# A Householder tridiagonalisation step with its signs, tail sum and B update formed otherwise

### What is the reference?

```python
deg = jnp.sum(A, axis=0) + jnp.sum(A, axis=1) - jnp.diagonal(A)
d_inv_sqrt = jnp.where(deg > 0, jax.lax.rsqrt(deg), 0.0)
L = jnp.diag(deg) - A
L_norm = d_inv_sqrt[:, None] * L * d_inv_sqrt[None, :]
_, U = jnp.linalg.eigh(L_norm)
agg = jnp.einsum('mn,bnd->bmd', U.T, features)
h = jax.nn.relu(agg @ W1 + b1)
out = h @ W2 + b2
return jnp.einsum('nm,bmd->bnd', U, out)
```

### What was edited?

The sign of the pivot comes from a comparison on VectorE instead of ScalarE's Sign; the tail's sum of squares moves from VectorE to ScalarE; y is dotted with the row before its pivot is replaced, and the dot product corrected by a column operation; the reciprocals of most steps are taken in one operation behind the loop; B is updated by one VectorE operation, behind the dot product with Q of the next step, instead of by ScalarE and GpSimd. B is held four times as large, and constants follow.

```diff
@@ -286,21 +285,14 @@
             for k in range(NSTEP):
                 q = k + 1
                 act.wait_ge(x_ready, k + 1)
-                act.activation(junk_a[:, q:N], xrow[k % 2][:, q:N], ACT.Square, accum_out=sumsq[:, :]).then_inc(sumsq_done, 1)
-                if k > 0 and k % RESCALE == 0:
-                    act.wait_ge(gamma_set, k // RESCALE)
-                act.activation(sgn[:, :], inv_gam[:, k:k + 1], ACT.Sign, scale=ZERO, bias=xrow[k % 2][:, q:q + 1])\
-                    .then_inc(sgn_done, 1)
+                act.activation(junk_a[:, q:N], xrow[k % 2][:, q:N], ACT.Square, scale=0.5, accum_out=sumsq[:, :])\
+                    .then_inc(sumsq_done, 1)
+                act.activation(junk_t[:, q + 1:N], xrow[k % 2][:, q + 1:N], ACT.Square, scale=0.5, accum_out=tail[:, :])\
+                    .then_inc(tail_done, 1)
                 if k in evacuate_at:
                     take_up(*evacuate_at[k])
                 if k in weight_at:
                     take_weight(weight_at[k])
-                act.wait_ge(factor_B_ready, k + 1)
-                if k > 0:
-                    act.wait_ge(B_updated, k)
-                act.activation(terms_B[:, q:N], xrow[k % 2][:, q:N], ACT.Copy, scale=upd[:, 0:1]).then_inc(terms_B_done, 1)
...
@@ -411,11 +403,8 @@
             for k in range(NSTEP):
-                q = k + 1
                 pool.wait_ge(sumsq_done, k + 1)
                 pool.tensor_tensor(norm[:, :], sumsq[:, :], half_col[:, :], ALU.pow).then_inc(norm_done, 1)
-                pool.wait_ge(terms_B_done, k + 1)
-                pool.tensor_tensor(BQ[:, 0, q:N], BQ[:, 0, q:N], terms_B[:, q:N], ALU.add).then_inc(B_updated, 1)
...
@@ -561,9 +550,9 @@
             for k in range(NSTEP):
                 q = k + 1
                 z = 2 if k % RESCALE == RESCALE - 1 else 1
+                pe.wait_ge(w_ready, k + 1)
                 if k > 0:
                     pe.wait_ge(B_updated, k)
-                pe.wait_ge(w_ready, k + 1)
                 pe.matmul(bank_y[k % 2][:, q:N], prod[:, z:z + 1].broadcast_to([N, N]), BQ[:, 0, q:N], start=True, stop=True)\
                     .then_inc(y_done, 1)
...
             def update_Q(x_q, k):
+                v.wait_ge(upd_ready, k + 1)
                 return own(v.scalar_tensor_tensor(Q[:, k + 1:N], x_q, upd[:, 1:2], Q[:, k + 1:N], ALU.mult, ALU.add))
+            def update_B(x_q, k):
+                v.scalar_tensor_tensor(Bm[:, k + 1:N], x_q, upd[:, 0:1], Bm[:, k + 1:N], ALU.mult, ALU.add)\
+                    .then_inc(B_updated, 1)
             for k in range(NSTEP):
                 q = k + 1
@@ -802,75 +796,74 @@
                 rescale = k % RESCALE == RESCALE - 1
                 gamma = gam_rep[:, k:k + 1]
                 beta = beta_big if rescale else inv_gam[:, k + 1:k + 2]
+                none = NONE * (SCALE if k < RESCALE else SCALE ** 3)
+                at_zt = 0
                 if k > 0:
-                    v.wait_ge(hh_own, at_upd)
-                    at_Q = update_Q(before, k - 1)
+                    at_zt = update_Q(before, k - 1)
                 if rescale:
-                    at_Q = own(v.reciprocal(gamma, inv_gam[:, k:k + 1]))
+                    at_zt = own(v.reciprocal(gamma, inv_gam[:, k:k + 1]))
                 elif k > 0 and k % RESCALE == 0:
-                    v.tensor_tensor(inv_gam[:, k:k + 1], beta_big, gam_rep[:, k - 1:k], ALU.mult).then_inc(gamma_set, 1)
+                    at_zt = own(v.tensor_scalar(inv_gam[:, k:k + 1], beta_big, gam_rep[:, k - 1:k], SCALE, ALU.mult, ALU.mult))
                 v.wait_ge(x_ready, k + 1)
-                at_tail = own(v.scalar_tensor_tensor(AU[:, q + 1:N], row[:, q + 1:N], 1.0, row[:, q + 1:N], ALU.mult, ALU.mult,
-                                                     accum_out=tail[:, :]))
+                if at_zt > 0:
+                    v.wait_ge(hh_own, at_zt)
+                z = 2 if rescale else 1
+                v.scalar_tensor_tensor(zt[:, q:N], Q[:, q:N], gamma if rescale else 1.0 / SCALE, x_q, ALU.mult, ALU.mult,
+                                       accum_out=prod[:, z:z + 1]).then_inc(w_ready, 1)
                 if k > 0:
-                    v.wait_ge(hh_own, at_Q)
-                z = 2 if rescale else 1
-                v.scalar_tensor_tensor(zt[:, q:N], Q[:, q:N], gamma if rescale else 1.0, x_q, ALU.mult, ALU.mult,
-                                       accum_out=prod[:, z:z + 1]).then_inc(w_ready, 1)
-                v.wait_ge(hh_own, at_tail)
-                at_alone = own(v.tensor_scalar(alone, tail[:, :], NONE, 2.0, ALU.is_le, ALU.mult))
+                    update_B(before, k - 1)
+                at_g = own(v.scalar_tensor_tensor(at_least, inv_gam[:, k:k + 1], -SCALE * ZERO, pivot, ALU.mult, ALU.is_le))
                 if k > 0:
                     v.wait_ge(B_updated, k)
-                own(v.scalar_tensor_tensor(dxs[:, q:N], Bm[:, q:N], 1.0, x_q, ALU.mult, ALU.mult, accum_out=prod[:, 0:1]))
-                v.wait_ge(hh_own, at_alone)
-                at_turned = own(v.scalar_tensor_tensor(turned, alone, -1.0, pivot, ALU.add, ALU.mult))
+                at_prod = own(v.scalar_tensor_tensor(dxs[:, q:N], Bm[:, q:N], 1.0 / SCALE, x_q, ALU.mult, ALU.mult,
+                                                     accum_out=prod[:, 0:1]))
+                v.wait_ge(hh_own, at_g)
+                at_half = own(v.scalar_tensor_tensor(half_turned, at_least, -0.5, pivot, ALU.add, ALU.mult))
+                v.wait_ge(tail_done, k + 1)
+                at_flipped = own(v.scalar_tensor_tensor(flipped, tail[:, :], none, at_least, ALU.is_le, ALU.is_equal))
+                v.wait_ge(hh_own, at_half)
+                at_half = own(v.scalar_tensor_tensor(half_turned, tail[:, :], none, half_turned, ALU.is_gt, ALU.mult))
                 if rescale:
                     v.wait_ge(w_ready, k + 1)
-                    own(v.tensor_tensor(prod[:, 1:2], prod[:, 2:3], inv_gam[:, k:k + 1], ALU.mult))
-                else:
-                    v.reciprocal(gamma, inv_gam[:, k:k + 1])
-                v.wait_ge(hh_own, at_turned)
-                v.wait_ge(sgn_done, k + 1)
-                at_neg_pivot = own(v.tensor_tensor(neg_pivot, turned, sgn[:, :], ALU.mult))
-                at_sgn = own(v.scalar_tensor_tensor(neg_sgn, alone, -1.0, sgn[:, :], ALU.add, ALU.mult))
-                v.wait_ge(hh_own, at_neg_pivot)
+                    at_prod = own(v.tensor_scalar(prod[:, 1:2], prod[:, 2:3], inv_gam[:, k:k + 1], 1.0 / SCALE,
+                                                  ALU.mult, ALU.mult))
+                v.wait_ge(y_done, k + 1)
+                at_xy = own(v.scalar_tensor_tensor(junk_v[:, q:N], y, 1.0 / SCALE, x_q, ALU.mult, ALU.mult, accum_out=xy))
                 v.wait_ge(norm_done, k + 1)
-                at_neg_v = own(v.tensor_tensor(neg_v, neg_pivot, norm[:, :], ALU.subtract))
-                v.wait_ge(hh_own, at_sgn)
-                at_beta = own(v.tensor_tensor(beta, norm[:, :], neg_sgn, ALU.mult))
-                v.wait_ge(hh_own, at_neg_v)
-                at_beta_v = own(v.scalar_tensor_tensor(beta_v, neg_v, -1e-18, norm[:, :], ALU.add, ALU.mult))
-                v.wait_ge(hh_own, at_beta)
-                at_v = own(v.tensor_tensor(pivot, pivot, beta, ALU.subtract))
-                own(v.tensor_tensor(shifted, BQ[:, :, q], beta.broadcast_to([N, 2]), ALU.mult))
-                v.wait_ge(hh_own, at_beta_v)
-                at_c = own(v.reciprocal(c, beta_v))
-                v.wait_ge(hh_own, at_v)
-                v.wait_ge(y_done, k + 1)
-                at_vy = own(v.scalar_tensor_tensor(junk_v[:, q:N], y, 1.0, x_q, ALU.mult, ALU.mult, accum_out=vy))
-                v.wait_ge(hh_own, at_c)
-                v.scalar_tensor_tensor(upd[:, 0:1], prod[:, 0:1], shifted[:, 0:1], c, ALU.subtract, ALU.mult)\
-                    .then_inc(factor_B_ready, 1)
-                v.wait_ge(hh_own, at_vy)
-                at_step_y = own(v.tensor_tensor(step_y, vy, c, ALU.mult))
-                at_upd = own(v.scalar_tensor_tensor(upd[:, 1:2], prod[:, 1:2], shifted[:, 1:2], c, ALU.subtract, ALU.mult))
-                v.wait_ge(hh_own, at_step_y)
+                v.wait_ge(hh_own, max(at_half, at_flipped))
+                at_norm_v = own(v.scalar_tensor_tensor(quarter_norm_v, norm[:, :], half_turned, sumsq[:, :], ALU.mult, ALU.add))
+                at_beta = own(v.scalar_tensor_tensor(beta, flipped, -0.5, norm[:, :], ALU.add, ALU.mult))
+                v.wait_ge(hh_own, at_norm_v)
+                at_c = own(v.reciprocal(c, quarter_norm_v))
+                v.wait_ge(hh_own, max(at_beta, at_xy, at_prod))
+                at_vy = own(v.scalar_tensor_tensor(neg_vy, y[:, 0:1], beta, xy, ALU.mult, ALU.subtract))
+                at_v = own(v.scalar_tensor_tensor(pivot, beta, -SCALE, pivot, ALU.mult, ALU.add))
+                at_diff = own(v.scalar_tensor_tensor(diff, BQ[:, :, q], beta, prod[:, 0:2], ALU.mult, ALU.subtract))
```

(46 more changed lines are left out.)

### What does the profiler show before the change?

The page is one execution under the profiler, slowest core; times in us unless marked ns, Lnnn a source line. Parts: engine busy times, 40 slices in busy tenths (PEclk is TensorE's granted clock), DMA queues, the critical chain, the costliest instruction groups (busy, mean ns, idle before and its releaser), DMA issues.

```text
span 523.7 us, 7772 instructions; the slowest of 8 cores (519.5 to 523.7 us)
## 1 busy us (share of the span) xinstructions
PE 234.0 (45%) x964; PEld 185.4 (35%) x964; DVE 479.1 (91%) x4057; ACT 176.5 (34%) x663; POOL 172.4 (33%) x357
## 2 busy tenths in 40 slices
PE   2334444454433343342222224307779500269984
PEld 1223333333322233232222223106669400156974
DVE  5999999999999999999999999997999999984456
ACT  2343344333434444433333332503544400004233
POOL 5333333333333434343333332302665400012301
PEclk9999999999999999999999999756998955559887
DMA  7300000000000000000000000000000000000001
GB/s 189 84 1 1 1 3 1 1 1 1 1 2 1 1 1 1 1 3 1 1 1 1 1 1 1 0 1 1 2 0 1 1 1 1 0 1 0 1 1 41
DMA packets 5159, 4.57 MB, mean 9 GB/s; under 512 B 466, under 2 KB 4084, under 8 KB 5108
## 3 DMA queue, kind: packets, MB, share of 16 engines
q1 hardware_dynamic: 5108, 4.08, 3.1%
HBM read 3.56 MB, written 0.52 MB: 8 GB/s over the span
## 4 chain that ended last, share of the span: by engine, by line
DVE 81%; PE 8%; issue 4%; POOL 4%; ACT 2%; DVEq 0%; POOLq 0%; ACTq 0%
DVE AU L814 5%; DVE xrow L859 4%; DVE BQ L794 4%; DVE zt L819 4%; DVE terms L998 4%; DVE hc L839 3%; DVE upd L853 3%; DVE hc L848 3%; DVE junk_v L851 3%; DVE hc L843 3%; DVE upd L857 3%; PE bank L658 3%; DVE polys L1003 3%; DVE dxs L825 3%; POOL norm L416 2%
## 5 line engine op out<-in xcount | busy, mean ns | idle before, releaser
L567 PE MATMUL bank<-BQ,prod 128*128 128x127 f32 (+62 forms) x252 | 83.3, 428 | 192.3 <-DVE zt L819 192.3
L567 PEld LDWEIGHTS bank<-BQ,prod 128*128 128x128 f32 x252 | 63.2, 311 | 217.0 <-POOL BQ L418 215.7
L418 POOL TENSOR_TENSOR BQ<-BQ,terms_B 128x127 f32<-128x127 f32 (+62 forms) x126 | 44.6, 354 | 190.7 <-ACT terms_B L303 190.7
L303 ACT ACTIVATE terms_B<-xrow,upd 128x127 f32<-128x127 f32 (+62 forms) x126 | 43.9, 348 | 183.1 <-DVE upd L853 183.1
L416 POOL TENSOR_TENSOR norm<-sumsq,half_col 128x1 f32<-128x1 f32 x126 | 72.0, 571 | 9.0 <-ACT junk_a L289 3.5
L600 PE MATMUL bank<-hid,WihT 128*128 128x128 f32 (+3 forms) x144 | 41.0, 444 | 6.5 <-POOL hid L431 5.7
L322 ACT ACTIVATE gates<-bank,b_col 128x128 f32<-128x128 f32 (+3 forms) x72 | 26.3, 425 | 44.2 <-PE bank L600 27.8
L814 DVE SCALAR_TENSOR_TENSOR AU<-xrow 128x126 f32<-128x126 f32 (+62 forms) x126 | 36.6, 290 | 0.0
L293 ACT ACTIVATE sgn<-inv_gam,xrow 128x1 f32<-128x1 f32 x126 | 35.6, 283 | 1.9 <-DVE inv_gam L811 0.7
L794 DVE SCALAR_TENSOR_TENSOR BQ<-xrow,upd,BQ 128x127 f32<-128x127 f32 (+62 forms) x126 | 35.3, 280 | 0.0
L600 PEld LDWEIGHTS bank<-hid,WihT 128*128 128x128 f32 x144 | 29.9, 222 | 14.1 <-POOL hid L431 6.3
(11 more groups left out here) (380 smaller groups left out, 801.4 us busy)
## 6 DMA issues: line engine op xcount, KB each, us to landing
xs<-in_x SPq DMA_DIRECT2D x2, 256.0 KB, 4.1
out<-wnat SPq DMA_DIRECT2D x4, 128.0 KB, 1.9
W_sb<-in_L_gnn_W SPq DMA_DIRECT2D x1, 192.0 KB, 3.3
Wqkv_sb<-in_L_gnn_Wqkv SPq DMA_DIRECT2D x1, 192.0 KB, 4.0
Wg_sb<-in_L_gnn_Wg SPq DMA_DIRECT2D x2, 64.0 KB
W_sb<-in_L_gnn_W SPq DMA_DIRECT2D x2, 64.0 KB, 2.4
adj_sb<-in_adj SPq DMA_DIRECT2D x1, 64.0 KB, 1.8
Wo_sb<-in_L_gnn_Wo SPq DMA_DIRECT2D x1, 64.0 KB, 2.7
```

Of the source, the lines that this page charges most:

```text
L303: act.activation(terms_B[:, q:N], xrow[k % 2][:, q:N], ACT.Copy, scale=upd[:, 0:1]).then_inc(terms_B_done, 1)
L418: pool.tensor_tensor(BQ[:, 0, q:N], BQ[:, 0, q:N], terms_B[:, q:N], ALU.add).then_inc(B_updated, 1)
L567: pe.matmul(bank_y[k % 2][:, q:N], prod[:, z:z + 1].broadcast_to([N, N]), BQ[:, 0, q:N], start=True, stop=True)\
```

### How fast was the old version?

| | before |
|---|---|
| median time of 3 runs | 525.11 us (524.77 to 525.12) |
| span of the profiled execution, slowest core | 523.7 us |
| spans of the 8 cores | 519.5 to 523.7 us |
| VectorE busy | 479.1 us, 91% of the span |
| TensorE matmul busy | 234.0 us, 45% |
| ScalarE busy | 176.5 us, 34% |
| GpSimd busy | 172.4 us, 33% |
| chain that ended last: VectorE | 81% of the span |

### Faster or slower?

The edit cost 12.3% of the run time.

The changed kernel took 589.54 us (589.47 to 589.83) against 525.12 us in the same session: a ratio of 1.1227 (95% interval 1.1214 to 1.1241), 64.4 us more. The profiled execution's span is 588.1 us, its slowest core's; the eight cores lie between 587.0 and 588.1 us.

The account below looks back on a forecast made before the run. The prediction took 126 serial Householder steps, bound by VectorE, with waits moving onto the path: a middle step 0.32 us longer, taken as 0.25 us per step, 31 us in all, giving 556 us, range 530 to 572.

Parts of the forecast that it names:

- VectorE's own work would fall a little: Householder loop: tail sum (0.38 us), a reciprocal and a few column operations leave VectorE; a B update of 0.29 us comes.
- everything behind the norm would move behind the dot product with y: End of each step: norm reduction through factors follow the dot product with y, about 1.0 us until next row, against 0.48.
- y would come little earlier than before: Middle step: B update ends near 0.97 us, TensorE's two passes take 0.68, so y comes at about 1.75.
- the sum: One middle step added up from row start through Q update, B update, TensorE and norm operations: 2.75 us, 0.32 more.
- narrow steps lose less: Narrow steps of the 126 should lose less than the middle step's 0.32 us; 0.25 us per step was taken.
- the deduction of 0.07 us a step: Loss per step taken as 0.25 us instead of 0.32, for narrow steps and TensorE's end being only modelled.
- The way to a faster kernel: y returns within some 0.35 us of TensorE's start, VectorE never waits: step about 2.38 us, kernel 519 us; faster: chance 0.18.

### Why was the prediction right in its direction and too small?

The main cause of the 64.4 us: in each of 126 steps the change put work in a row that had run side by side. The dot product with y was moved ahead of the operations that need the norm, and a correction was put behind it; the B update was moved to VectorE, between the Q column and TensorE's product. With both put back, and all else of the change kept, the kernel took 530.72 us: 58.8 of the 64.4 us were theirs. Put back alone, the dot product's place and correction gave back 29.5 us and the B update 20.7, 8.6 less than both together. The wait of VectorE for y does not account for that: with the B update alone put back it still was 31.6 us, of 34.5 in the changed kernel. What differs is the dot product with Q, on which TensorE's product waits: with the B update alone put back GpSimd's addition ran beside it and these dot products summed to 38.8 us, with both put back to 30.7.

- That VectorE's own work would fall a little: its instruction times in the loop did, from 526 to 504 us. But they overlapped less, and VectorE was occupied 21.1 us longer there and idle 42.8 us longer.
- That everything behind the norm would move behind the dot product with y, and that this would lengthen the step: right. In a step from a row of 75 columns to one of 74 the stretch from that dot product to the next row was forecast at 1.0 us against 0.48 and measured 1.07. Moving the norm's operations ahead of it, with the correction left in place, gave back only 8 us (581.43), because they then delay the dot product to 2.18 us into the step. With the correction gone too, and the factors of the two updates formed ahead of the next row's, the kernel took 560.08 us.
- That y would come little earlier than before, at about 1.75 us into that step: this is the step that failed, by size. The dot product with y, which waits for it, started at 1.93. The dot product with Q was put 0.03 us behind the Q update and started 0.11 us behind its end, 0.61 us into the step instead of 0.52; TensorE started 0.15 us behind the end of the B update, and I had left about 0.10; 0.04 us from the product's end to VectorE were not in the sum. That makes the 0.18 us.
- With the 0.07 us of the stretch behind it this makes that step 3.00 us and not 2.75: 0.57 us more than before, where I had 0.32.
- That narrow steps lose less: right. Between rows of 23 and 22 columns a step went from 2.25 to 2.63 us, 0.38 more. The mean over the loop is 64.4 / 126 = 0.51 us, so the deduction of 0.07 us a step that I made for this, and because the profile only models when TensorE ends, was about right (0.57 to 0.51); it was taken from too small a sum.
- The way to a faster kernel, y within 0.35 us of TensorE's start, did not come about: the product alone took 0.68 us, and VectorE waited for TensorE before 123 of the 126 dot products.
- Two of the hand-offs in that sum, from the Q update to the dot product with Q and from the B update to TensorE's product, were longer than they had to be because of the order of waits. With these two pairs of waits exchanged and nothing else changed, the kernel took 572.04 us, 17.5 us less. This is more than half of what the forecast fell short by (589.5 - 556 = 33.5 us).

The chain of waits of the changed kernel shows the longer hand-off as a piece of its own, at the line of the wait on the Q update (L810), between the Q update and the dot product with Q. Columns: start us, us, what.

```profile
184.06 0.21 DVE BQ L783
184.27 0.03 issue
184.30 0.02 DVEq L810
184.32 0.05 issue
184.38 0.24 DVE zt L812 x2
184.62 0.22 DVE BQ L787
184.84 0.14 issue
184.97 0.69 PE bank L556 x2
```

The Trainium skill, page "Perfetto Trace Analysis", section "Identifying Dependency Chains", says that an instruction which waits on several engines may get separate semaphore instructions ahead of it for the further conditions. The piece at L810 is of this kind, though both of its waits are for VectorE's own work. Here the wait split off was the one on the Q update, which ends last, and with the order of the two exchanged the piece was gone and the hand-off shorter (0.03 us for 0.11).

The Trainium skill, page "VectorE: DVE Perf Modes", section "Rules for kernel authors", advises for chained VectorE operations to keep their number small and not to mind the semaphores. The trace disagrees for short dependent operations: in one step of the changed kernel a column operation (one value per partition) that did not need the one before it started 0.07 us after that one (182.04 to 182.11), and one that waited for its result 0.19 us after it (182.04 to 182.23). The change ran 347 VectorE instructions fewer and was 64.4 us slower, though it moved work between engines as well.

What stays open: the 5.6 us that remain with both parts undone were not divided among the signs, the tail sum, the reciprocals and two hand-offs on VectorE that still had the longer order of waits, the one to the dot product with Q and the one to the first operation with the norm. The exchange of waits was not tried on that kernel, so whether the rest of the change would save time with it is not shown. Nor is the B update's share parted from TensorE's hand-off, which was 0.05 us with the B update put back alone, and 0.15 us in the changed kernel.

### What carries over to other kernels?

In a chain of small steps, count what follows the last arrival, not the number of operations. An operation that waits for another engine belongs behind all that can be done without it, provided that this does not delay it by as much: here moving the norm's operations ahead gave 8 us, and 29.5 us only with the correction gone as well. Where an instruction has two waits, look in the trace for which of them ends last, and try both orders; here it was shorter to ask first for the one that ended last.

### What did the runs show of the hardware that was not expected?

- The order of two waits in front of one instruction changed the hand-off on VectorE from 0.11 to 0.03 us and the one from VectorE to TensorE from 0.15 to 0.06 us; over 126 steps the kernel got 17.5 us faster from both together, with nothing else changed.
- Two parts of the change were worth 58.8 us together and 50.2 us one by one. Close to the difference is what the dot product with Q, on which TensorE waits, took over the loop: 38.8 us where GpSimd's addition started 0.04 us ahead of it, with the B update alone back, and 30.7 us where it started 0.23 us ahead, with both back. That this is the whole of it is not shown.
- With GpSimd adding two tiles of 75 columns beside it, VectorE's dot product with Q took 0.39 us, and 0.23 us without that addition. In the kernel before the addition lay beside the tail sum, which took 0.38 us. Taking it from GpSimd to VectorE there ended the collision (0.23 us), but VectorE then took 0.29 us for the update itself, and the kernel before became 11.5 us slower by it.
